# A windowed-attention and FFN layer on 8 cores: scores in four PSUM banks, fills in three, work moved from VectorE to ScalarE

**Trace summary.** One profiled execution on the slowest core, in us unless ns is written; L12 is line 12 of the kernel. 1 busy time (PEld: TensorE's weight loads), 2 busy tenths in 40 slices (PEclk: granted clock), 3 DMA queues, 4 the chain that ended last, 5 costly groups with the idle time before them and its releaser, 6 DMA issues.

```text
span 2269.5 us, 39763 instructions; the slowest of 8 cores (2245.5 to 2269.5 us)
## 1 busy us (share of the span) xinstructions
PE 2062.1 (91%) x12226; PEld 1068.8 (47%) x12226; DVE 1661.0 (73%) x2856; ACT 624.5 (28%) x1272; POOL 441.4 (19%) x574
## 2 busy tenths in 40 slices
PE   6588889988988857989999999999999999999998
PEld 5256555555655523434444444444444444444443
DVE  3687888887877786768966857857857857818855
ACT  3255445444454433334201101101201102101100
POOL 0133333324555454132000000000000000000001
PEclk9799999999999977999999999999999999999999
DMA  9999989985999897696453533434434433422322
GB/s 284 220 243 204 206 197 233 207 210 124 224 210 201 224 272 234 211 293 203 127 178 118 158 115 131 148 112 139 140 112 139 142 112 103 153 75 94 131 75 112
DMA packets 254381, 386.52 MB, mean 170 GB/s; under 512 B 177024, under 2 KB 189696, under 8 KB 239616
## 3 DMA queue, kind: packets, MB, share of 16 engines
q1 hardware_dynamic: 224928, 310.96, 49.5%
q10 hardware_dynamic: 28224, 62.99, 8.2%
q0 software_dynamic: 1024, 10.03, 3.1%
HBM read 290.13 MB, written 70.25 MB: 159 GB/s over the span
## 4 chain that ended last, share of the span: by engine, by line
PE 69%; DMA 9%; DVE 7%; DVEq 7%; issue 4%; ACT 1%; SPq 1%; POOL 0%; ACTq 0%; POOLq 0%
PE ps L935 34%; PE ps L980 17%; PE ps L628 6%; DMA PT<-P 4%; PE ps L800 3%; DVEq L1069 2%; PE ps L637 2%; DVEq L1193 1%; DMA localT<-localQ 1%; DVE ps L1067 1%; PE ps L1007 1%; PE ps L998 1%; DVE pm L1485 1%; DMA stage<-tq 1%; DVEq L1082 1%
## 5 line engine op out<-in xcount | busy, mean ns | idle before, releaser
L935 PE MATMUL ps<-xqT,ring 128*128 128x512 bf16 x4096 | 894.4, 381 | 28.4 <-DMA xqT<-xqTM 15.2
L935 PEld LDWEIGHTS ps<-xqT,ring 128*128 128x128 fp8e4 x4096 | 401.2, 98 | 518.9 <-issue 43.9
L1790 ACT ACTIVATE sg<-ps,mcols 128x512 f32<-128x512 f32 x256 | 176.2, 688 | 1041.4 <-PE ps L935 970.6
L980 PE MATMUL ps<-ring,q 128*128 128x512 fp8e4 x1792 | 390.2, 379 | 0.0
L1445 DVE TENSOR_TENSOR inner<-sg,ps 128x512 f32<-128x512 f32 x256 | 174.8, 683 | 162.2 <-PE ps L935 158.1
L980 PEld LDWEIGHTS ps<-ring,q 128*128 128x128 bf16 x1792 | 175.4, 98 | 208.3
L1617 ACT ACTIVATE P<-ps,nmax 128x128 bf16<-128x128 f32 x512 | 146.7, 373 | 335.5 <-DVE nmax L1070 304.2
L1485 DVE TENSOR_REDUCE pm<-inner 128x512 f32<-128x2048 f32 (+2 forms) x57 | 205.4, 3603 | 2.7 <-DVE inner L1445 2.4
L1412 DVE TENSOR_TENSOR qt<-inner,sxbc 128x512 f32<-128x512 f32 x256 | 174.9, 683 | 4.1 <-issue 0.5
L1425 DVE TENSOR_SCALAR q<-qt 128x512 bf16<-128x512 f32 x256 | 108.9, 426 | 89.1 <-PE ps L980 89.0
L1907 POOL TENSOR_TENSOR ors<-omv,cols 128x1 f32<-128x1 f32 x32 | 11.8, 370 | 776.5 <-DVE omv L1545 776.5
(11 more groups left out here) (153 smaller groups left out, 2268.8 us busy)
## 6 DMA issues: line engine op xcount, KB each, us to landing
ring<-tape SPq DMA_DIRECT2D x96, 1024.0 KB, 5.2
slab<-tff SPq DMA_DIRECT2D x160, 512.0 KB, 5.6
res<-xin SPq DMA_DIRECT2D x32, 512.0 KB, 6.2
y1d<-res SPq DMA_DIRECT2D x32, 512.0 KB, 6.7
ys<-y1d SPq DMA_DIRECT2D x32, 512.0 KB, 7.3
y1nd<-ys ACTq DMA_DIRECT2D x32, 512.0 KB, 2.9
dslab<-tff ACTq DMA_DIRECT2D x32, 512.0 KB, 10.3
yb<-y1nd SPq DMA_DIRECT2D x32, 512.0 KB, 7.0
```

The source lines that it names most:

```text
L935: mm = e.matmul(pf(bs + og % 4), seg[:, ((og % 8) * 8 + k) * 128:((og % 8) * 8 + k + 1) * 128], xqT(i)[:, k * 512:(k + 1) * 512], start=(k ...
L980: mm = e.matmul(pf(bk + t), A("q2")[:, kk * 512 + t * 128:kk * 512 + (t + 1) * 128], seg[:, (kk % 16) * 512:(kk % 16 + 1) * 512], start=(k ...
L1790: e.activation(A("sg")[:, (c % 2) * 512:(c % 2 + 1) * 512], pf(bank_s(i) + (2 * c) % 4), AF.Silu, scale=A("mcols")[:, 0:1]).then_inc(sm["a ...
```

**Old kernel.**

- time, median of 3 (lowest to highest): 2271.95 us (2269.88 to 2273.77)
- time of the profiled execution: 2271.1 us
- its span on the slowest core (all cores): 2269.5 us (2245.5 to 2269.5)
- TensorE busy: 2062.1 us (91%)
- VectorE busy: 1661.0 us (73%)
- ScalarE busy: 624.5 us (28%)
- GpSimd busy: 441.4 us (19%)
- TensorE busy, 200 to 600 us: 356.8 us of 400
- TensorE busy, 800 to 900 us: 59.1 us of 100
- TensorE busy, 1000 to 1600 us: 578.9 us of 600

**Computes.**

```python
def attn(x):                                   # x (B, S, 1024), 16 heads of 64
    q, k, v = split(x @ qkv_w + qkv_b)
    local = window_attention(q, k, v)          # each query sees 128 keys behind it
    pooled = x.reshape(B, 64, S // 64, D).mean(2)
    rq, (rk, rv) = x @ rq_w + rq_b, split(pooled @ rkv_w + rkv_b)
    lat = softmax(where(latent_older, rq @ rk.T / 8, -1e9)) @ rv
    remote = lat @ rout_w + rout_b
    gate = sigmoid(local @ gl_w + remote @ gr_w)
    return (gate * local + (1 - gate) * remote) @ out_w + out_b

def weight_quant(w):                           # ternary, by the mean of |w|
    scale = 1 / clip(mean(abs(w)), 1e-5)
    return clip(round(w * scale), -1, 1) / scale

def ffn(x):                                    # bitlinear: quantised x, quantised w
    return bitlinear(silu(bitlinear(x, w_gate)) * bitlinear(x, w_up), w_down)

x = layernorm(x + attn(x))
x = layernorm(x + ffn(x))
```

**Patch.** Scores alternate between banks 0, 1 and 2, 3, and wait for the exponentials of two steps before. The value product has bank 4 alone and waits for the normalisation of the step before. Fills go round banks 5 to 7, each waiting for the fill three before it. From the third unit on the k projection is evacuated by ScalarE too, as it was for the first two, and all weight sums are on ScalarE. The q and k projections stand in other steps, and the sums of the pooled tokens one step later.

```diff
@@ -50,12 +50,12 @@
-FILL = [[("o", 2, -2), ("o", 3, -2), ("q", 0, 1), ("at", 0, -1)],
-        [("lpv", 0, -1), ("q", 1, 1), ("q", 2, 1), ("q", 3, 1)],
-        [("r", 0, -1), ("r", 1, -1), ("r", 2, -1), ("r", 3, -1), ("rkv", 0, 0), ("k", 0, 1)],
-        [("ls", 0, 0), ("rq", 0, 1), ("k", 1, 1)],
-        [("g", 0, -1), ("g", 1, -1), ("g", 2, -1), ("g", 3, -1), ("k", 2, 1), ("k", 3, 1)],
-        [("v", 0, 1), ("v", 1, 1)],
+FILL = [[("o", 2, -2), ("o", 3, -2), ("at", 0, -1)],
+        [("lpv", 0, -1), ("q", 0, 1), ("q", 1, 1), ("q", 2, 1)],
+        [("r", 0, -1), ("r", 1, -1), ("r", 2, -1), ("r", 3, -1), ("rkv", 0, 0), ("q", 3, 1)],
+        [("ls", 0, 0), ("rq", 0, 1), ("k", 0, 1)],
+        [("g", 0, -1), ("g", 1, -1), ("g", 2, -1), ("g", 3, -1), ("k", 1, 1), ("k", 2, 1)],
+        [("k", 3, 1), ("v", 0, 1), ("v", 1, 1)],
         [("v", 2, 1), ("v", 3, 1)],
         [("o", 0, -1), ("o", 1, -1)]]
...
@@ -114,17 +114,17 @@
 def fill_bank(kind, part, u):
-    return 4 + FILL_AT[kind, part, u] % 4
+    return 5 + FILL_AT[kind, part, u] % 3
 def fill_before(kind, part, u):
-    n = FILL_AT[kind, part, u] - 4
+    n = FILL_AT[kind, part, u] - 3
     if n < 0:
         return None
     k, p, w = FILLS[n]
     if k == "k":
-        return k_done(w, p)
+        return "a_k", 4 * w + p + 1
     if k == "q":
         return "a_q", q_count(w, p)
     nm, per = LEAVES[k]
...
@@ -136,21 +136,18 @@
...
 def p1_done(s):
     if s < P1_1:
         return 2 * max(s - P1_0, 0)
-    return min(2 * (P1_1 - P1_0) + 5 * (s - P1_1) // 4, NCH)
+    v, j = divmod(s - P1_1, 8)
+    return min(2 * (P1_1 - P1_0) + 10 * v + (0, 1, 2, 3, 4, 4, 6, 8)[j], NCH)
 def p1_chunks(s):
...
@@ -686,10 +682,10 @@
         b = 2 * u + g
         cur, prev = (b % 4) * 128, ((b - 1) % 4) * 128
         e.wait_ge(sm["a_q"], q_count(u, qd))
-        nm, count = k_done(u, qd)
-        e.wait_ge(sm[nm], count)
-        if s >= 1:
-            e.wait_ge(sm["a_exp"], s)
+        e.wait_ge(sm["a_k"], 4 * u + qd + 1)
+        if s >= 2:
+            e.wait_ge(sm["a_exp"], s - 1)
+        bk = 2 * (s % 2)
         for n in range(2):
             for hh in range(2):
                 och = 2 * qd + n
...
@@ -697,14 +693,14 @@
                             (u % 2) * 2048 + och * 256 + g * 128:(u % 2) * 2048 + och * 256 + (g + 1) * 128]
                 kr = A("kT")[hh * 64:hh * 64 + 64, och * 512:(och + 1) * 512]
                 if not first(u, g) and prev + 128 == cur:
-                    mm = e.matmul(pf(hh).rearrange("p (w n c) -> p w n c", w=2, n=2)[:, :, n], q,
+                    mm = e.matmul(pf(bk + hh).rearrange("p (w n c) -> p w n c", w=2, n=2)[:, :, n], q,
                                   kr[:, prev:prev + 256].rearrange("p (w c) -> p w c", w=2),
                                   start=True, stop=True)
                 else:
...
@@ -714,8 +710,8 @@
         b = 2 * u + g
         e.wait_ge(sm["g_sel"], s + 1)
         e.wait_ge(sm["v_v"], 4 * u + 2 * g + 2)
-        if s >= 2:
-            e.wait_ge(sm["v_nrm"], s - 1)
+        if s >= 1:
+            e.wait_ge(sm["v_nrm"], s)
         for n in range(4):
             head = 4 * qd + HO[n]
             for half in range(2):
...
@@ -723,7 +719,7 @@
-                mm = e.matmul(pf(2 + s % 2, n * 65, (n + 1) * 65), A("PTm")[:, o:o + 128],
+                mm = e.matmul(pf(4, n * 65, (n + 1) * 65), A("PTm")[:, o:o + 128],
...
@@ -869,22 +862,24 @@
                     if now:
                         t_rkv(e, v)
                     if new:
-                        t_qk(e, "k", v + 1, 0)
+                        t_qk(e, "q", v + 1, 3)
                 if j == 3:
                     if now:
                         t_ls(e, v)
                     if v + 1 < NU:
                         t_rq(e, v + 1)
                     if new:
-                        t_qk(e, "k", v + 1, 1)
+                        t_qk(e, "k", v + 1, 0)
                 if j == 4:
                     if old:
                         for i in range(4):
                             t_g(e, v - 1, i)
                     if new:
+                        t_qk(e, "k", v + 1, 1)
                         t_qk(e, "k", v + 1, 2)
+                if j == 5:
+                    if new:
                         t_qk(e, "k", v + 1, 3)
-                if j == 5:
                     if v + 1 < NU:
                         t_v(e, v + 1, 0)
                         t_v(e, v + 1, 1)
...
@@ -1091,14 +1084,6 @@
...
-
-    def v_k(e, u, i):
-        e.wait_ge(sm["t_k"], 4 * u + i + 1)
-        c0 = ((2 * u) % 4) * 128
-        e.tensor_tensor(A("kT").rearrange("p (o c) -> p o c", c=512)[:, 2 * i:2 * i + 2, c0:c0 + 256],
-                        pf(fill_bank("k", i, u)).rearrange("p (o c) -> p o c", c=256),
-                        A("bcols")[:, 8 + 2 * i:10 + 2 * i].unsqueeze(2).to_broadcast([128, 2, 256]),
-                        ALU.add).then_inc(sm["v_k"], 1)
...
@@ -1277,11 +1256,11 @@
                 if 0 <= s - 3 < NS:
                     v_nrm(e, s - 3)
                 if j == 0:
-                    if now and v >= 1:
-                        v_pool(e, v)
                     if last and v != NU:
                         v_y1(e, v - 2, 2)
                         v_y1(e, v - 2, 3)
+                if j == 1 and now and v >= 1:
+                    v_pool(e, v)
                 if v == NU and j == 1:
                     v_y1(e, v - 2, 2)
                     v_y1(e, v - 2, 3)
...
@@ -1614,7 +1581,7 @@
             p_ready(e, s - 3)
         for n in range(4):
             o = (s % 3) * 512 + n * 128
-            op = e.activation(A("P")[:, o:o + 128], pf(n // 2, n % 2 * 128, n % 2 * 128 + 128), AF.Exp,
+            op = e.activation(A("P")[:, o:o + 128], pf(2 * (s % 2) + n // 2, n % 2 * 128, n % 2 * 128 + 128), AF.Exp,
                               bias=A("nmax")[:, (s % 2) * 4 + n:(s % 2) * 4 + n + 1])
         op.then_inc(sm["a_exp"], 1)
...
@@ -1646,9 +1613,8 @@
     def a_p1(e, k):
         e.wait_ge(sm["ch%d" % (k % 4)], (k // 4 + 1) * 16)
-        n = k // 4 * 3 + k % 4 - 1
-        if n >= 1:
-            e.wait_ge(sm["a_p1"], n)
+        if k >= 1:
+            e.wait_ge(sm["a_p1"], k)
         e.activation(A("junk"), A("slab")[:, (k % 4) * 1024:(k % 4 + 1) * 1024], AF.Abs,
                      accum_out=A("acc")[:, k:k + 1]).then_inc(sm["a_p1"], 1)
...
@@ -1724,19 +1690,25 @@
                 if v == 0 and j == 0:
                     for i in range(4):
                         a_k(e, 1, i)
-                if j == 0:
+                if j == 0 and old:
+                    a_at(e, v - 1)
+                if j == 1 and new:
+                    for i in range(3):
+                        a_q(e, v + 1, i)
+                if j == 2 and new:
+                    a_q(e, v + 1, 3)
+                if j == 3 and new:
+                    a_k(e, v + 1, 0)
+                if j == 4 and new:
+                    a_k(e, v + 1, 1)
+                    a_k(e, v + 1, 2)
+                if j == 5:
                     if new:
-                        a_q(e, v + 1, 0)
-                    if old:
-                        a_at(e, v - 1)
-                if j == 1 and new:
-                    for i in range(1, 4):
-                        a_q(e, v + 1, i)
-                if j == 4 and now:
-                    a_lexp(e, v)
+                        a_k(e, v + 1, 3)
+                    if now:
+                        a_lexp(e, v)
                 for k in p1_chunks(s):
-                    if k % 4 != 0:
-                        a_p1(e, k)
+                    a_p1(e, k)
                 for k in p2_chunks(s - 1):
                     a_p2(e, k)
                 for k in p2_chunks(s - 2):
```

More of the change, by code:

```diff
@@ L136, in q_count @@
     return 2 * i + u + 1 if u < 2 else 4 * u + i + 1
-def k_done(u, i):
-    return ("a_k", 4 * u + i + 1) if u < 2 else ("v_k", 4 * (u - 2) + i + 1)
 def down_chunk(n):
@@ L254 @@
     "c_id c_b c_in c_end a_xb x1_ld a_k stg0 stg1 stg2 stg3 v_cast w_rout w_o w_gl w_gr xb_ld x_tr res_ld0 res_ld1 y1_st0 y1_st1 "
-    "v_setup ch0 ch1 ch2 ch3 v_p1 a_p1 t_mean v_mean g_p2 a_p2 tw0 tw1 tw2 tw3 "
+    "v_setup ch0 ch1 ch2 ch3 a_p1 t_mean v_mean g_p2 a_p2 tw0 tw1 tw2 tw3 "
     "dch0 dch1 dch2 dch3 dch4 dch5 "
-    "t_x a_x t_q a_q t_k v_k t_v v_v t_rq v_rq v_pool t_rkv v_rkv "
+    "t_x a_x t_q a_q t_k t_v v_v t_rq v_rq v_pool t_rkv v_rkv "
     "t_sc v_max a_exp p_tr0 p_tr1 g_sel t_pv v_nrm l_tr0 l_tr1 "
@@ L381, in s_chunk @@
                 e.wait_ge(sm["a_p2"], m - NCH + 1)
-            elif m % 4 == 0:
-                e.wait_ge(sm["v_p1"], m // 4 + 1)
             else:
-                e.wait_ge(sm["a_p1"], m // 4 * 3 + m % 4)
+                e.wait_ge(sm["a_p1"], m + 1)
         e.dma_start(out=A("slab")[:, (n % 4) * 1024:(n % 4 + 1) * 1024],
@@ L642, in t_v_first @@
     def t_v_first(e):
[L643 to L653, removed]
+        for pair in ((0, 1), (2, 3)):
+            bk = {i: t_bank(e, "v", i, 0) for i in pair}
```

(45 more changed lines are left out.)

**Effect.** The kernel now needs 0.81% less time.

The changed kernel takes 2253.66 us (median of 4, 2248.27 to 2255.6), the one before 2270.91 us in the same comparison. The ratio is 0.9919 with a 95% interval of 0.9897 to 0.9940: 17 us less.

The account below looks back on a forecast made before the run. In attention neither TensorE nor VectorE was taken as saturated; a loop between them, scores waiting for exponentials and these for VectorE's mask and maximum, idled TensorE. 2272 - 37 + 10 gave about 2245 us, 8 times in 10 between 2224 and 2270.

Parts of the forecast that it names:

- The sign and the range: Whole kernel: 2245 us, 8 times in 10 between 2224 and 2270; faster by over 0.2% given 0.80.
- 37 of the 41 us as recovered: Attention, 150 to 850 us: scores' 41.1 us wait for the last exponentials goes, 37 us of it counted as gained.
- The work taken off VectorE: Attention: 56 k evacuations and 24 weight sums leave VectorE, 68 us; ScalarE takes about as much and has room.
- The added 10 us for three fill banks: Attention: fourth remote fill and pooled product wait one evacuation more, 0.69 us, in each of about 15 units.
- The strongest other way: Attention: TensorE stops behind evacuation groups, 45 us, half the freed wait moves; near 2297 us; slower by over 0.2%: 0.11.

**Why the prediction was right in its sign and wrong in its reasons.**

**What sets the outcome.** The kernel got faster, by 17 us to 2253.7 us, because of the new order of work within a unit; the four score banks and the work moved to ScalarE add nothing to that which can be measured. With only the schedule changed (projections in other steps, pooled sums and latent exponentials one step later, a new table of weight sums) the kernel before took 2248.6 us against 2268.7 us beside it, ratio 0.9925 against 0.9919 for the whole change. Its parts give less alone: the projections 1.0003, the pooled sums 0.9968. With the last k projection in step 5, which had only two value projections as fills, the wait ahead of step 6's scores went from 1.21 to 0.05 us a unit. With the pooled sums behind the residual additions, the q projections of the next step found their bank free; where only the projections were moved they waited for it, and step 1's idle time rose from 0.86 to 1.73 us a unit.

**The sign and the range held, in part by luck.** 2245 us was forecast, 2224 to 2270 us as range; 2253.7 us was measured. The gain came from a term that the sum did not have, while the terms that it had came to about nothing together.

**The step that failed: "37 of the 41 us as recovered" by freeing the scores from the last exponentials.** The wait did vanish, from 41.1 us to 1.3 us on the slowest cores, which looks like a confirmation. Two comparisons show that it was not the gain. With that wait put back into the changed kernel it took 2242.2 us, ratio 0.9880, no slower than the change, and seven units took 316.8 us against 316.7 us. And where VectorE keeps its old work and the schedule is the new one, going from two score banks to four (with three fill banks and one value bank) removed 54.5 us of waits for exponentials before the FFN, and some 45 us came back as other waits, 21.5 us of them the value product's for the normalisation; the ratio went from 0.9925 to 0.9909, within the noise. The prediction had allowed 4 us for what stays behind the last normalisation. In the change itself, from 150 to 850 us and as a mean of eight cores, the waits for exponentials fell from 52.5 to 1.1 us, while those for the normalisation rose from nothing to 12.6 us, for masked probabilities from 7.2 to 15.8 us, for remote evacuations from 16.9 to 26.5 us and of the gates for tanh from nothing to 7.3 us.

Why were the exponentials late? In steps 16 to 72 of the kernel before they follow VectorE's maxima within 0.5 us, and those were late: in step 6 of the kernel before VectorE begins mask and maximum 1.8 us after the end of the scores, as it is at other work all that time, and in the changed kernel 0.4 us. With the schedule alone it is still 1.9 us, and exponentials are waited for 37.4 us on one core where the kernel before has 56.8 us. So the schedule removed the wait ahead of step 6 and not the lateness; the maxima come early only where VectorE's work is moved too.

**The work taken off VectorE, 68 us by the prediction.** The 56 evacuations and 24 sums took 67 us and are gone; net, 53 us of busy time left VectorE, as other instructions took longer (the 64 that use tanh 62.8 instead of 54.3 us, mean of eight cores). Put back into the changed kernel, the work costs nothing that can be measured: 2253.5 us, ratio 0.9909. It is worth 8 us in the seven units with weight sums, which the start and the later units give back. Moved alone in the kernel before, it made that slower, 2285.5 us, ratio 1.0064: tanh came later, behind a k evacuation and two sums in ScalarE's order (11.6 us of waits), and so did masked probabilities (39.5 us instead of 15.4 us), here not by late exponentials but by the transposing DMAs, which landed 9.9 instead of 6.6 us after their issue, with the last of the slab and residual loads issued 0.6 us instead of 3.7 us ahead of them (read from the traces, not isolated by a run). The prediction argued from ScalarE's 48 and 51% that it has room; busy time says nothing of when its results, and the loads that wait for them, come.

**The added 10 us for three fill banks.** This term was about right. The wait for remote evacuations grew from 18.1 to 28.1 us before the FFN, mean of eight cores; 2 to 3 us of that came with the new schedule on four banks already. Not counted were the gates, 8.6 us by the same mean, and the start, where the scores of step 0 came 4.3 us later; four banks there gave 3.5 us back that were gone by step 8.

**What the sum left out: the schedule itself.** The prediction named neither the moved projections nor the moved pooled sums with a price. A hint stood in the trace of the kernel before: TensorE waited ahead of steps 6 and 7, behind the steps whose fills are two value projections and nothing else.

**The strongest other way** (three fill banks make TensorE stop 3 us more in each of 15 units, and half of the freed wait moves to the value product, 2297 us) didn't come: the stops that it named cost about 10 + 9 us, not 45 us. Its second half was near: 21 of the 51 us that left the exponentials stand before the value product.

The Trainium skill, Perfetto Trace Analysis, section Optimization Strategy, says that a gap repeating in the engine that should be saturated can mean too few buffers in SBUF or PSUM. Here a gap of 1.21 us repeated ahead of step 6 in every unit, and it went to 0.05 us with the number of banks unchanged: in this case the order of work made it.

Open remain: what the banks or the moved work are worth together on the old schedule, which no run has; how much the table of weight sums and the step of the latent exponentials add to the two moves; and why the 3.5 us of the start are gone by step 8. That ScalarE's extra work costs 4 us in steps 72 to 120 is traced but not isolated: the value product waits 6.6 us for masked probabilities against 1.9 us with VectorE's work put back, and the gates 3.6 us for tanh against next to nothing. The exponentials of step 5 are not later there (they end 3.7 us after the start of their scores, against 5.0 us), but their transposes land 8.3 instead of 5.3 us after the issue.

**What to carry to other kernels.**

A wait that is frequent on the critical engine names the place, not the cause: before giving it a second buffer, ask which engine's queue made the awaited result late, and sum each engine's work by step. Where engines run fixed orders side by side, put a filler into the step in which the critical engine runs short, and look at what the move puts in front of the evacuations that free its bank; of two moves one can be worth nothing alone and still be needed for the gain of both. A term for moved work has to be read from the order of the receiving engine's queue, and from the transfers that wait for its results, not from its busy share.

**What the runs showed that was not expected.**

ScalarE at 50% of busy time had no room for the work on the old schedule: with k's evacuations and all weight sums added to the kernel before, TensorE's waits for exponentials fell from 41.1 to 19.0 us, those for masked probabilities rose from 15.4 to 39.5 us and those for tanh to 11.6 us, and the kernel lost 0.64%. By the traces the largest of these is a detour through the DMA queue: the load of the next weight slab waits for a sum on ScalarE, so it and the residual loads behind it are issued right ahead of a transpose that TensorE needs. And six late exponentials in the last unit (19.8 us of wait), with the scores' wait put back into the changed kernel, cost nothing that shows: the last unit took 4.0 us longer and the way from there to the FFN 5.4 us less.
